# Axial attention block: score tails of both tiles in one go, layer-norm tails turned by one transpose, smaller weight loads, time weights times values on four column groups

## The diff under test

- Space scores: the tail quads of both tiles of a group are issued together in the first call; the second call holds only the main quads of its tile.
- Layer norms before the space attention and the MLP: the normalised tails of both tiles are laid side by side, so one transpose turns both, and one ScalarE activation instead of two evicts them; VectorE writes the first tile in two pieces.
- Time weights times values: head pairs 0 to 3 of a tile stand on four groups of 32 columns, and pairs 4 and 5 of both tiles form a third set; the output keeps 128 + 64 rows instead of 96 + 96, and the bias row of ones moves into `ot_all`.
- Weights: W1 and W2 arrive in smaller pieces at other steps, and the time output weights are loaded by the other DMA queue at the end of the layer before.
- Order at the stage changes: some VectorE work of the first space steps is moved, and at one step (`ahead`) TensorE turns weights first.

The diff, without declarations and constants:

```diff
+def pair_rows(t, p):
+    row = p * 2 * DH if p < 4 else t * QROWS + (p - 4) * 2 * DH
+    return slice(row, row + 2 * DH)
 def quad_at(t, j):
...
         self.alone = self.closing and not self.old_s
+        self.ahead = k == GROUPS + 3
         self.v_soon, self.v_late = beside and soon, beside and not soon
...
                  .then_inc(done, 16)
+        def load_wo(queue, kind, l):
+            if kind == "t":
+                queue.dma_start(wo["t"][:, 0, :], wide("Wo_t", l, 0, P)).then_inc(s_wb, 16)
+                queue.dma_start(wo["t"][0:TAIL, 1, :], wide("Wo_t", l, P, D)).then_inc(s_wb, 16)
+                queue.dma_start(wo["t"][TAIL:TAIL + 1, 1, :], w["bo_t"][bass.ds(l, 1), :]).then_inc(s_wb, 16)
+            else:
+                queue.dma_start(wo["s"][0:CH, :, :], chunks("Wo_s", l)).then_inc(s_wb, 16)
+                queue.dma_start(wo["s"][CH:CH + 1, 0, :], w["bo_s"][bass.ds(l, 1), :]).then_inc(s_wb, 16)
...
-        def normal(k, g):
-            return flat(k, g)[:, 0:GT * D].rearrange("p (t d) -> p t d", t=GT)
+        def pieces(k, t):
+            if k == "t":
+                return ((0, D, t * D),)
+            return ((0, D, 0),) if t == 1 else ((0, P, D + TAIL), (P, D, D))
...
                         load_qkv(sp, "t", l + 1, s_wt)
+                if s.now_s and s.now.c == GROUPS - 2 and not s.now.last_layer:
+                    l = s.now.l + 1
+                    sp.wait_ge(wo_mm["t"], l * GROUPS)
+                    apart(sp)
+                    load_wo(sp, "t", l)
                 if s.now_s and s.now.c == GROUPS - 1 and not s.now.last_layer:
...
             load_qkv(sp, "s", 0, s_wb)
+            load_wo(sp, "t", 0)
...
                     apart(sp)
-                sp.dma_start(ostage[g.u][0:CH, :, :], ot_all[0:CH, :, bass.ds(g.n * GTOK, GTOK)])\
-                  .then_inc(s_ostage[g.u], 16)
+                if g.c == 0:
+                    sp.wait_ge(s_ones, ONES_PARTS)
+                    apart(sp)
+                sp.dma_start(ostage[g.u][:, :, :], ot_all[:, :, bass.ds(g.n * GTOK, GTOK)]).then_inc(s_ostage[g.u], 16)
...
                 for t in range(GT):
-                    pe.transpose(bank(dst, t * P, (t + 1) * P), normal(k, g)[:, t, 0:P], ident[:, :])
-                for t in range(GT):
-                    at = t * D + (TAIL if k == "t" or t == 0 else P)
-                    mm = pe.transpose(bank(dst, GTOK + t * P, GTOK + (t + 1) * P), flat(k, g)[:, at:at + P],
+                    at = pieces(k, t)[0][2]
+                    pe.transpose(bank(dst, t * P, (t + 1) * P), flat(k, g)[:, at:at + P], ident[:, :])
+                for j, at in enumerate((TAIL, D + TAIL) if k == "t" else (P,)):
+                    mm = pe.transpose(bank(dst, GTOK + j * P, GTOK + (j + 1) * P), flat(k, g)[:, at:at + P],
                                       ident[:, :])
...
             def scores_space(g, t):
                 if t == 0:
                     scores_ready(g)
                 pe.wait_ge(sub_done, g.tile(t))
                 apart(pe)
-                for quads in ((0, 1), (2,)):
+                for four in (((0, 0), (0, 1)), ((0, 2), (1, 2))) if t == 0 else (((1, 0), (1, 1)),):
                     for s in range(SSEQ):
-                        for j in quads:
-                            mm = score(g, t, j, s, L, (S0 * BANK) + t * (QUAD * L) + quad_at(t, j) * (QUAD * L))
+                        for tile, j in four:
+                            mm = score(g, tile, j, s, L, S0 * BANK + (tile + quad_at(tile, j)) * (QUAD * L))
                 mm.then_inc(s_mm, 1)
...
                 pe.wait_ge(s_ptt, (g.N + 1) * (16 * TSEQ))
-                for t in range(GT):
-                    for c in range(2):
-                        for e in range(2):
-                            for j in range(3):
-                                p = 3 * c + j
-                                o = ps[32 * j:32 * j + 32, (O0 + t) * BANK + c * P:(O0 + t) * BANK + (c + 1) * P]
-                                at = block_at(t, p // 2) * P + (2 * (p % 2) + e) * T
-                                mm = pe.matmul(o.rearrange("p (s q) -> p s q", s=TSEQ), vt[g.w][:, t, p, e, :],
-                                               ptt[:, :, at:at + T], start=(e == 0), stop=(e == 1))
+                for four in ([(0, p) for p in range(4)], [(1, p) for p in range(4)],
+                             [(t, p) for t in range(GT) for p in (4, 5)]):
+                    for e in range(2):
+                        for t, p in four:
+                            at = (O0 + t) * BANK + (p // 4) * P
+                            o = ps[pair_rows(t, p), at:at + P]
+                            at = block_at(t, p // 2) * P + (2 * (p % 2) + e) * T
+                            mm = pe.matmul(o.rearrange("p (s q) -> p s q", s=TSEQ), vt[g.w][:, t, p, e, :],
+                                           ptt[:, :, at:at + T], start=(e == 0), stop=(e == 1))
                 mm.then_inc(av_mm, 2)
             def out_projection(kind, g, src, dst):
                 for t in range(GT):
                     for c in range(2):
-                        rows = CH + 1 - c
+                        rows = (P, TAIL + 1)[c] if kind == "t" else CH + 1 - c
                         mm = pe.matmul(bank(dst, t * D, (t + 1) * D), src[0:rows, c, t * P:(t + 1) * P],
...
             def step(s):
+                if s.ahead:
+                    turn_weights(s.old, 0, None)
                 if s.mlp and not s.alone:
                     out_projection_space(s.mlp)
                 if s.prev_proj:
                     turn_space(s.prev_proj)
-                if s.old_s and s.mlp:
+                if s.old_s and s.mlp and not s.ahead:
                     turn_weights(s.old, 0, s.end_row)
...
                 for t in range(GT):
-                    ins = dve.tensor_scalar(normal(k, g)[:, t, :],
-                                            h[:, bass.ds(g.n * GT + t, 1), :].rearrange("p o d -> p (o d)"),
-                                            mv[k][g.u][:, t, 0:1], rstd[k][g.u][:, t:t + 1], ALU.subtract, ALU.mult)
+                    for lo, hi, at in pieces(k, t):
+                        ins = dve.tensor_scalar(flat(k, g)[:, at:at + hi - lo],
+                                                h[:, bass.ds(g.n * GT + t, 1), lo:hi].rearrange("p o d -> p (o d)"),
+                                                mv[k][g.u][:, t, 0:1], rstd[k][g.u][:, t:t + 1],
+                                                ALU.subtract, ALU.mult)
                 ins.then_inc(xnd[k], 1)
...
                     stats("2", s.mlp)
+                if s.old_s and s.exp_behind(s.k - 1):
+                    sum_inverse(s.old, 1, 1, rs_s[1])
+                    normal_space(s.old, 1)
                 if s.end:
                     normalise("t", s.end)
                 if s.mlp:
                     normalise("2", s.mlp)
-                if s.old_t:
-                    turn_time(s.old)
+                if s.old_t and s.now_s:
+                    max_sub(s.now, 0, 1)
                 if s.proj and not s.mlp:
                     residual("t", s.proj)
                     stats("s", s.proj)
-                    if s.now_t:
-                        normalise("s", s.proj)
-                if s.now:
+                if s.old_t:
+                    turn_time(s.old)
+                if s.proj and s.now_t:
+                    normalise("s", s.proj)
+                if s.now and not (s.old_t and s.now_s):
                     max_sub(s.now, 0, 2 if s.now_t else 1)
...
                         max_sub(s.now, 1, 1)
-                    sum_inverse(s.now, 1, 1, rs_s[1])
-                    normal_space(s.now, 1)
+                    if not s.exp_behind(s.k):
+                        sum_inverse(s.now, 1, 1, rs_s[1])
+                        normal_space(s.now, 1)
...
                 apart(act)
-                for rows, lo, hi, into, c in ((slice(0, P), 0, GTOK, 0, 0), (tail(0), GTOK, GTOK + P, GTOK, 1),
-                                              (tail(1), GTOK + P, 2 * GTOK, GTOK, 1)):
-                    scale, offset = gain(arr, g.l, rows, c)
-                    ins = act.activation(dst[rows, into:into + hi - lo], bank(src, lo, hi)[rows, :], ACT.Identity,
-                                         scale=scale, bias=offset)
+                for c, lo, hi in ((0, 0, GTOK), (1, GTOK, GTOK + P)):
+                    scale, offset = gain(arr, g.l, slice(0, P), c)
+                    ins = act.activation(dst[:, lo:hi], bank(src, lo, hi), ACT.Identity, scale=scale, bias=offset)
                 ins.then_inc(x_cp[k], 1)
...
                 apart(act)
+                batch, col = bass.ds((g.n >> 3) & (B - 1), 1), (g.n & (GPB - 1)) * LPG
+                dst = ot_all[:, 0, :].rearrange("p (b t l) -> p b t l", b=B, t=T)[:, batch, :, bass.ds(col, LPG)]\
+                    .rearrange("p b t (h l) -> p (b t) h l", h=GT)
```

(58 more changed lines are left out.)

## The computation

```python
x = x + forward(group_norm(x))              # x: (B=2, T=32, L=64, D=192) f32

def forward(h, params):                     # scan over 4 layers
    def block(h, p):
        h = h + axial_attn(layer_norm(h), mode="time")    # over T, for each (b, l)
        h = h + axial_attn(layer_norm(h), mode="space")   # over L, for each (b, t)
        h = h + gelu(layer_norm(h) @ w1 + b1) @ w2 + b2   # hidden width 768
        return h

def axial_attn(x, Wq, Wk, Wv, Wo, bo, mode):              # 12 heads of 16 channels
    q, k, v = heads(x @ Wq), heads(x @ Wk), heads(x @ Wv)
    w = softmax(q @ k.T / 4)                              # per head and sequence
    return (w @ v) @ Wo + bo
```

## Where the time went without the edit

| what | value |
|---|---|
| median of three runs | 2012.86 us (2011.11 to 2013.12) |
| the profiled execution | 1999.42 us, span 1997.7 us |
| TensorE matmul (PE), busy | 1809.2 us, 91% |
| TensorE weight load (PEld), busy | 1576.0 us, 79% |
| VectorE (DVE), busy | 1240.5 us, 62% |
| ScalarE (ACT), busy | 1264.5 us, 63% |
| GpSimd (POOL), busy | 727.4 us, 36% |

### One profiled run, no edit

The page is one execution under the profiler, slowest core; times in us unless marked ns, Lnnn a source line. Parts: engine busy times, 40 slices in busy tenths (PEclk is TensorE's granted clock), DMA queues, the critical chain, the costliest instruction groups (busy, mean ns, idle before and its releaser), DMA issues.

```text
span 1997.7 us, 57928 instructions
## 1 busy us (share of the span) xinstructions
PE 1809.2 (91%) x22080; PEld 1576.0 (79%) x22080; DVE 1240.5 (62%) x2536; ACT 1264.5 (63%) x3140; POOL 727.4 (36%) x1373
## 2 busy tenths in 40 slices
PE   6688899999988889999988888999998898999996
PEld 3576689898876768989877667898887776898986
DVE  4655766766445567777645566767654557666661
ACT  2454577778644557777854456877775555777772
POOL 4565422323245523232335542323233652323220
PEclk8799999999998989999999999999999998999998
DMA  4133100000013210000003320000001332000000
GB/s 88 29 98 100 49 10 10 14 6 8 23 47 107 75 33 14 10 14 2 22 21 83 100 63 10 14 10 10 6 25 36 108 83 84 13 10 25 26 13 17
DMA packets 82805, 75.48 MB, mean 38 GB/s; under 512 B 21072, under 2 KB 73304, under 8 KB 82520
## 3 DMA queue, kind: packets, MB, share of 16 engines
q1 hardware_dynamic: 76032, 64.56, 12.3%
q10 hardware_dynamic: 6488, 7.09, 1.2%
HBM read 18.13 MB, written 3.15 MB: 11 GB/s over the span
## 4 chain that ended last, share of the span: by engine, by line
PE 72%; ACT 5%; DMA 5%; DVE 5%; issue 5%; POOL 4%; SPq 3%; ACTq 0%; DVEq 0%; POOLq 0%
PE ps L697 13%; PE ps L680 9%; PE ps L639 8%; PE ps L577 7%; PE ps L524 5%; DMA ptt<-p 5%; PE ps L686 5%; PE ps L631 4%; PE ps L598 4%; PE ps L612 4%; PE ps L530 3%; SPq L350 3%; PE ps L543 3%; PE ps L468 2%; POOL kbd L1265 2%
## 5 line engine op out<-in xcount | busy, mean ns | idle before, releaser
L1265 POOL TENSOR_SCALAR kbd<-k,mask 128x256 f32<-128x256 f32 (+1 forms) x1024 | 416.4, 432 | 235.7 <-ACT q L1054 235.7
L908 DVE TENSOR_REDUCE sm<-p 128x12 f32<-128x768 f32 (+1 forms) x192 | 182.5, 950 | 154.2 <-ACT p L1078 154.0
L697 PE MATMUL ps<-w,gt 128*128 128x192 f32 x1536 | 270.0, 333 | 7.0 <-ACT ot_all L1094 5.0
L697 PEld LDWEIGHTS ps<-w,gt 128*128 128x128 f32 x1536 | 251.9, 192 | 13.2 <-issue 5.9
L889 DVE TENSOR_REDUCE mx<-ps 128x12 f32<-128x768 f32 (+1 forms) x192 | 182.2, 949 | 114.9 <-PE ps L577 114.6
L873 DVE TENSOR_TENSOR h<-h,ps 128x384 f32<-128x384 f32 x192 | 105.2, 548 | 217.5 <-PE ps L697 169.4
L1256 POOL TENSOR_TENSOR rstd_t<-ve_t,mhalf 128x2 f32<-128x2 f32 x64 | 45.0, 703 | 506.7 <-DVE ve_t L844 506.7
L577 PE MATMUL ps<-kbd,q 64*32 64x128 f32 (+1 forms) x4608 | 203.6, 317 | 14.1 <-DVE p L900 9.9
L1078 ACT ACTIVATE p<-p 128x768 f32<-128x768 f32 x192 | 156.2, 838 | 69.3 <-DVE p L900 68.4
L900 DVE TENSOR_TENSOR p<-ps,mx 128x768 f32<-128x768 f32 x192 | 183.8, 957 | 20.5 <-DVE mx L889 1.3
L680 PEld LDWEIGHTS ps<-x,w 128*128 128x128 f32 x1536 | 176.7, 192 | 23.1 <-ACT x L1038 19.4
(11 more groups left out here) (98 smaller groups left out, 3574.2 us busy)
## 6 DMA issues: line engine op xcount, KB each, us to landing
ptt<-p SPq DMA_DIRECT2D x256, 96.0 KB
ostage<-ot_all SPq DMA_DIRECT2D x64, 192.0 KB, 2.6
stage<-xt_all SPq DMA_DIRECT2D x64, 128.0 KB, 2.0
stage<-xt_all SPq DMA_DIRECT2D x128, 32.0 KB, 1.9
h<-in_x SPq DMA_DIRECT2D x8, 384.0 KB, 6.0
xt_all<-in_x SPq DMA_DIRECT2D x1, 3072.0 KB, 13.1
out<-h SPq DMA_DIRECT2D x16, 192.0 KB, 2.0
w<-in_L_conv_W ACTq DMA_DIRECT2D x4, 576.0 KB
```

What stands on the lines that cost most here:

```text
L697: mm = pe.matmul(bank(O0, t * D, (t + 1) * D), gt[g.u][:, m, t * P:(t + 1) * P], w2[:, m, :], start=(m == 0), stop=(m == MT - 1))
L908: dve.tensor_reduce(sm[:, 0:heads], pr[g.u][t][:, :].rearrange("p (h k) -> p h k", h=heads), AX.X, ALU.add).then_inc(sum_done, inc)
L1265: ins = pool.tensor_scalar(kb[:, j, :], k[:, :], mask[:, j:j + 1], 0.0, ALU.mult, ALU.add)
```

## Measured

Faster: a run takes 3.8% less time than it did.

The changed kernel takes 1935.11 us (median of four runs, 1929.01 to 1938.31), against 2011.98 us for the kernel before on the same chip: a ratio of 0.9617 with a 95% interval of 0.959 to 0.9644, some 77 us less. The prediction was 1950 us in 1915 to 1978 us. The profiled execution has a span of 1933.5 us in place of 1997.7 us, 64 us less: the one of the kernel before, at 1999.42 us, was some 13 us faster than the median of its kernel, so the traces can place 64 of the 77 us. TensorE's matmuls are busy 1736.9 us in place of 1809.2 us, VectorE 1265.1 us in place of 1240.5 us, ScalarE 1203.2 us in place of 1264.5 us.

A forecast was written before the change was run, and what follows sets the result against it. The prediction took TensorE to bound the kernel where the MLP runs beside the space attention. It summed 40 us there, 15 us in the time stage and 8 us at stage changes to 63 us, so 1950 us, range 1915 to 1978 us.

The forecast's parts named there:

- 40 us from the steps in which the MLP runs beside the space attention: MLP beside space attention: TensorE bounds, 0.73 us less a step, 47 us over 64 groups; 40 counted for idle edge steps.
- 15 us from the time attention's steps: Time stage, weights times values: six sets of four instead of eight of three, 31 us over 64 groups, half counted.
- 8 us from the stage changes: Stage changes: new VectorE order and smaller weight loads may take out some waits, counted as 8 us.
- 0.73 us a step: MLP beside space attention: 0.51 us from one set of score tails fewer plus 0.22 us from tail transposes.
- the 0.22 us that was forecast: MLP beside space attention: two layer norms save one tail transpose each, 0.22 us a step.
- 0.51 us: Space score calls: tails estimated as half of a 1.02 us call; one set serves both tiles, so 0.51 us goes.
- the 47 us that 64 groups would give: MLP beside space attention: 0.73 us a step over 64 groups, before the cut to 40 us for idle edge steps.
- TensorE's 31 us: Time stage, weights times values: 1.95 to about 1.46 us, 0.49 us less, 31 us over 64 groups.
- I count half: Time stage: 15 of 31 us, as the turned weights' chain through GpSimd, VectorE and DMA is not shortened.
- The danger that was named: Time weights times values: fourth column group not running beside the others, 60 us more, about 2059 us; chance of slower 0.04.

## Review

### Why the prediction was right, and where its terms missed

**The total held, in part by luck: two terms that were too large met one that was far too small.** Forecast were 63 us less; measured were about 77 us. By stage it said 40 us from the steps in which the MLP runs beside the space attention (here MLP steps), 15 us from the time attention's steps (time steps) and 8 us from the stage changes. The profiled executions, which differ by 64 us, show about 30 us, 3.5 us and some 37 us, and some 6 us given back, mostly in the first four steps of the layers.

**Main cause: the order at the change from time to space attention.** With the new order alone, put into the kernel before, the kernel took 1964.6 us in place of 2009.5 us, a ratio of 0.9788 (0.9746 to 0.983) or some 43 us, more than half of the whole gain; with the order alone put back in the changed kernel it took 1970.6 us in place of 1935.1 us. In the steps of that change VectorE had waited 1.69 us for GpSimd's normalisation of the time weights and then, behind the turn of the weights, the residual and the statistics, 0.88 us for GpSimd's inverse deviation. Taking the residual and the statistics ahead of the turn lets each piece of VectorE's work cover the other's wait. The first space step went from 10.87 to 8.59 us. Counting the 32 steps of a layer from 0, with time attention in the first 16, steps 15 to 17 returned from 115.0 to 137.5 us over four layers, and the kernel to 1958.9 us, when that one place was put back. Step 19, where the second tile's weights are normalised a step later and TensorE turns weights first, was 17.1 us shorter in the traces.

**The step that failed in size: "the new order on VectorE and the smaller weight loads may take some waits out of the stage changes; I count 8 us".** The wait was in the trace before, in VectorE's timeline around the turn: in each layer idle stretches of 1.69 and 0.88 us in some three steps running, and mostly the first of them in the next step too, with independent work right behind it. The forecast did not read those rows and gave the term a token size; it measured some 37 us in the traces, and 43 us with the order alone. The loads had no part that could be shown: whole again at their old steps, the kernel took 1941.1 us, a ratio of 0.9662 (0.9629 to 0.9696) that overlaps the 0.9617 (0.959 to 0.9644) of the changed kernel.

**MLP steps: the mechanism was right, the size 0.73 us a step against 0.65 us measured.** TensorE is the only engine in the chain there, before and after, and the step fell from 20.39 to 19.74 us. The transposes gave the 0.22 us that was forecast. The scores gave 0.43 us and not 0.51 us, since the call that was left with its main quads alone takes 0.59 us and not half of 1.02 us. The further miss was the count: the forecast took 40 us of the 47 us that 64 groups would give, but the full 0.65 us appears in about nine steps of each layer, and 23.8 us come from them; six us more come from the steps on either side. The two tail changes alone (the joint score tails and the joint tail transpose), in the kernel before, gave 22 us in all (1989.0 us, ratio 0.9891, 0.9857 to 0.9925); step 19 was 6.6 us longer with them in the traces, while its order was still the old one.

**Time steps: half of TensorE's 31 us was counted, and 3.5 us came in the compared executions.** That four column groups run at once was right: weights times values fell from 1.95 to 1.52 us, 0.43 us a group and 28 us over 64 groups of TensorE time. What failed is "I count half". In these steps TensorE's product stands in a ring: when it ends the next four transfers into `ptt` are issued, 0.1 us later, and when they land the next product starts. Over 36 rounds of the time stage TensorE's part of the ring fell by 0.51 us in the mean (2.22 to 1.71 us), but the time from the issue of the transfers to the next product grew by 0.49 us (5.62 to 6.11 us), and the round stayed at 7.9 us. TensorE's waits for `ptt` ahead of the product grew from 37.7 to 48.3 us in all. VectorE's own round of maximum, subtraction, sum, reciprocal and turn is nearly as long as the shorter rounds of this ring, 6.96 us in many rounds of both traces, with 1.04 us of waiting for ScalarE's exponential and 1.69 us for GpSimd. In these rounds of the changed kernel it was not what released the transfers, as the turn that they need had always ended before the product did. With GpSimd's part cut to one head block of 24, VectorE's round fell to 5.81 us, ten time steps a layer took 307.0 us in place of 315.6 us over the four layers, 0.2 us a step, and the kernel 1926.1 us in place of 1935.1 us. Why the transfers took longer is open. These stages vary from execution to execution: in the four profiled executions with four column groups and the full normalisation these ten steps take 310.9 to 315.6 us, in the three without them 319.1 to 325.6 us, so the size of the term is about 8 us, an estimate from these seven.

**The danger that was named did not come.** The fourth column group ran beside the other three (1.52 us for six sets, 0.25 us a set, against 0.24 us with 1.95 us for eight sets of three), so the case for which the forecast gave 2059 us did not arise.

Open are the parts of the later normalisation and of TensorE's earlier turn in step 19, whether the small loads help by a few us, and the four column groups by themselves: they were never run alone, and the 43 us of the order and the 22 us of the tails leave some 12 us of the 77 us for them and the loads together.

### What to carry to other kernels

Where an engine works in order and waits for two helpers in one step, look in its timeline for independent work standing right behind each wait: here the new order moved no work off any engine and gave some 43 us, of which some 22 us came from putting a turn behind a residual and its statistics, against 22 us for all the TensorE work that the two tail changes removed. Size each removed piece by the stage whose chain holds its engine: 0.65 us of TensorE was worth 0.65 us where TensorE was the chain, and 0.43 us was worth little where a ring through TensorE and a transfer set the step, as the issue of the transfer took 0.42 us longer in the round that was compared (6.89 us before, 6.93 us after). Before shortening a loop, measure the ones beside it: here VectorE's round of 6.96 us and the ring through the transfers had nearly the same length, and with VectorE's shortened to 5.81 us the ring still took some 6.6 us.

### What the runs showed of the hardware that was not expected

A wait of TensorE can cost more than its length. In the step of the second layer in which TensorE now turns weights first (step 19, counted from 0), the kernel before leaves TensorE idle for 2.38 us until VectorE's normalised rows come. The windows of the kernel before show the granted clock from there on (window, length, busy us and instructions of PE, PEld, DVE, ACT, POOL, granted clock, DMA share, GB/s):

```profile
727.00:729.00 2.00, 0.00 (x0) 0.00 (x0) 1.12 (x4) 0.00 (x0) 1.79 (x4) 0.90 0.35 98
729.00:732.60 3.60, 3.60 (x22) 2.67 (x22) 3.15 (x8) 2.22 (x5) 3.11 (x7) 0.58 0.01 2
732.60:735.40 2.80, 2.80 (x26) 2.75 (x25) 2.62 (x6) 1.23 (x2) 0.71 (x1) 1.00 0.00 0
```

After the idle stretch TensorE works 3.6 us at a granted clock of 0.58, mostly the lower of its two levels, 1.2 GHz, and returns to the higher, 2.4 GHz. In the changed kernel the wait in the corresponding place is 0.43 us long, for a subtraction on VectorE, and the clock stays:

```profile
705.00:707.00 2.00, 1.57 (x19) 1.21 (x17) 1.84 (x3) 1.18 (x3) 2.00 (x6) 1.00 0.19 62
707.00:710.00 3.00, 3.00 (x32) 2.75 (x25) 2.59 (x7) 1.16 (x2) 2.32 (x4) 1.00 0.15 49
```

With only the score tails and the tail transposes changed and the old order kept, TensorE waited 2.24 and 0.84 us in the same step, the half clock lasted from 731 to 737 us, and the main products of the MLP took 5.25 us there in place of the 2.88 us of the changed kernel. In these traces the shorter wait gave back its own length and that of the slow stretch behind it.
